# A block inverse that starts from the identity instead of from its first level

## The diff under test

VectorE no longer writes the first level into X by a second product per key bank, and no longer adds the identity. ScalarE copies the identity into X: once at its program's start and then in each round just ahead of the squares of the last chunk pair, once the products of the last chunk that read X have been issued and are complete. VectorE then copies the odd columns of U into X under a new mask for level 0, with the instruction that the later levels use. GpSimd's two products that made DB0 go. The constants grow by one full mask of 512 columns less the old one of 64 (3,012 to 3,460 columns of four bytes on 128 partitions).

```diff
-    cols.append(((j // 2 == i // 2) & (j % 2 == 0) & (i % 2 == 1)) * 1.0)
-    for lv in range(1, LEVELS):
+    for lv in range(LEVELS):
...
-NCONST = 2 * P + C + C + (LEVELS - 1) * HALF + C + 4
+NCONST = 2 * P + C + LEVELS * HALF + C + 4
...
         @block.scalar
         def _(act):
             act.wait_ge(s["ld_const"], 16 * n_const)
+            def clear_inverse():
+                act.activation(X[:, :].rearrange("p b c i -> p (b c) i"), eye.unsqueeze(1).broadcast_to([P, BB * NC, C]),
+                               ACT.Copy).then_inc(s["eye_c"], 1)
+
+            clear_inverse()
             for t in range(NT):
...
                 for c in range(1, NC, 2):
                     i = c // 2
+                    if c == NC - 1 and R.nxt:
+                        for b in range(BB):
+                            wait_full(act, R, "vn", (NC - 1) * BB + b)
+                        clear_inverse()
                     bank, _ = wait_full(act, R, "o", i)
...
                 for i in range(4):
...
-                    dve.scalar_tensor_tensor(U[:, b, c4], src, -1.0, DB[:, b, c4, :], ALU.mult, ALU.mult)
-                    dve.scalar_tensor_tensor(X[:, b, c4], src, -1.0, DB0[:, b, c4, :], ALU.mult, ALU.mult
+                    dve.scalar_tensor_tensor(U[:, b, c4], src, -1.0, DB[:, b, c4, :], ALU.mult, ALU.mult
                                              ).then_inc(s["u_c"], 1)
                 if last is not None:
                     scale_o(last, 3)
...
-                over_all = eye.unsqueeze(1).broadcast_to([P, BB * NC, C])
-                x_all = X[:, :].rearrange("p b c i -> p (b c) i")
-                dve.tensor_tensor(x_all, x_all, over_all, ALU.add).then_inc(xs, 1)
+                dve.wait_ge(s["eye_c"], R.at(1, 0, 1))
+                into_odd(0, flat(U)).then_inc(xs, 1)
                 if last is not None:
                     gated(last, 3)
...
+            def into_odd(lv, src):
+                n = 1 << lv
+                def odd(t):
+                    return t.rearrange("p (q d n) -> p q d n", d=2, n=n)[:, :, 1, :]
+                dve.memset(carry[:, 1:2], 0.0)
+                return dve.copy_predicated(odd(flat(X)), masks[lv].rearrange("p (q n) -> p q n", n=n).bitcast(I32), odd(src))
...
-            def first_level(R, b):
-                pool.wait_ge(s["dec_pool"], R.at(5 + b + 1, 9, 9))
-                pool.tensor_tensor(DB0[:, b, :, :], DB[:, b, :, :], first_mask.unsqueeze(1).broadcast_to([P, NC, C]),
-                                   ALU.mult).then_inc(s["dec_pool"], 1)
```

More of the change, by code:

```diff
@@ L150, in build @@
         DB = sb("DB", [P, BB, NC, C])
-        DB0 = sb("DB0", [P, BB, NC, C])
         U = sb("U", [P, BB, NC, C])
@@ L191, in build @@
         eye = cst[:, 2 * P:2 * P + C]
-        first_mask = cst[:, 2 * P + C:2 * P + 2 * C]
-        masks = [cst[:, 2 * P + 2 * C + HALF * n:2 * P + 2 * C + HALF * (n + 1)] for n in range(LEVELS - 1)]
+        masks = [cst[:, 2 * P + C + HALF * n:2 * P + C + HALF * (n + 1)] for n in range(LEVELS)]
         causal = cst[:, NCONST - 4 - C:NCONST - 4]
@@ L249, in build @@
         scs = flat(z)[:, 0:1024].rearrange("p (k h b c) -> p k h b c", k=2, h=HQK, b=B)
-        gw = [t for buf in (DB, DB0, Dm) for t in (flat(buf, S)[:, 0, :], flat(buf, S)[:, 1, :])]
+        gw = [t for buf in (DB, U, Dm) for t in (flat(buf, S)[:, 0, :], flat(buf, S)[:, 1, :])]
         resets = flat(P1, S)[:, 1, :]
@@ L727, in decays @@
                 par = 0 if R.head else 1 - R.par
-                act.wait_ge(s["dec_pool"], R.at(1, 9, 9))
+                act.wait_ge(s["dec_pool"], R.at(1, 7, 7))
                 act.activation(ed[:, :, :], ed[:, :, :], ACT.Exp).then_inc(s["dec_small"], 1)
@@ L735, in decays @@
                 for b in range(BB):
-                    act.wait_ge(s["dec_pool"], R.at(3 + 2 * b, 9, 9))
+                    act.wait_ge(s["dec_pool"], R.at(3 + 2 * b, 7, 7))
                     act.activation(Dm[:, b, :, :], Dm[:, b, :, :], ACT.Exp).then_inc(s["dec_act"], 1)
@@ L971, in begin @@
             def begin(R, last=None):
-                dve.wait_ge(s["dec_pool"], R.at(0, 9, 9))
+                dve.wait_ge(s["dec_pool"], R.at(0, 7, 7))
                 for i in range(4):
@@ L1008, in invert @@
                     done = [wait_full(dve, R, "p2", (lv, b))[1] for b in range(BB)]
[L1009 to L1016, removed]
+                    into_odd(lv, flat(ps_p2)).then_inc(xs, 1)
                     dve.wait_ge(xs, R.at(1 + 2 * lv, 0, 11))
@@ L1132, in decay @@
                                        ALU.subtract).then_inc(s["dec_pool"], 1)
-                    pool.wait_ge(s["dec_pool"], R.at(2 + 2 * b, 9, 9))
+                    pool.wait_ge(s["dec_pool"], R.at(2 + 2 * b, 7, 7))
                     pool.tensor_tensor(Dm[:, b, :, :], Dm[:, b, :, :], causal.unsqueeze(1).broadcast_to([P, NC, C]),
@@ L1229, in _ @@
                 with_beta(HEAD, b)
-            for b in range(BB):
-                first_level(HEAD, b)
             lengths(HEAD)
@@ L1246, in body @@
                         with_beta(R, c - 3)
-                    elif R.nxt and c > 4:
-                        first_level(R, c - 5)
                 if R.nxt:
```

## The computation

```python
g = jnp.cumsum(g.reshape(Bq, H, NC, CHUNK), axis=-1)
decay = jnp.where(tril, jnp.exp(g[..., :, None] - g[..., None, :]), 0.0)
M = jnp.where(stril, jnp.einsum('bhncd,bhnmd->bhncm', k_beta, k) * decay, 0.0)
T = jax.scipy.linalg.solve_triangular(eye + M, jnp.broadcast_to(eye, M.shape), lower=True)
v_c = jnp.einsum('bhnij,bhnjd->bhnid', T, v_beta)
k_cumdecay = jnp.einsum('bhnij,bhnjd->bhnid', T, k_beta * jnp.exp(g)[..., None])
```

## The kernel as it stood

| what | value |
|---|---|
| median of the runs | 2588.58 us |
| the profiled execution: its own time, its span | 2588.13 us, 2586.3 us |
| PE busy | 2430.3 us (94%) |
| DVE / ACT / POOL busy | 1670.5 / 1493.0 / 1809.1 us |
| chain that ended last, by engine | PE 62%, DVE 31%, issue 4%, ACT 1%, DMA 1% |
| DVE L981, first level of X, 128 instructions of 128x256 | 53.1 us |
| DVE L989, identity added, 32 instructions of 128x1024 | 70.8 us, 2213 ns each |
| DVE L980, U, 128 instructions of 128x256 | 54.1 us |
| DVE L1015, masked copy of later levels, 128x512 | 160 instructions, 702 / 729 / 1319 ns (least, median, most) |

### Its profile

How to read it: one execution, slowest core, us unless ns; L and a number is a source line. 1 busy time by engine, 2 the same in 40 slices (tenths; PEclk the granted TensorE clock), 3 DMA queues, 4 the chain that set the end, 5 groups by cost and what they waited for, 6 DMA issues and landing times.

```text
span 2586.3 us, 102174 instructions
## 1 busy us (share of the span) xinstructions
PE 2430.3 (94%) x44496; PEld 1880.6 (73%) x44496; DVE 1670.5 (65%) x2955; ACT 1493.0 (58%) x3237; POOL 1809.1 (70%) x1837
## 2 busy tenths in 40 slices
PE   4899999999999999999999999999999999999899
PEld 3677777777777777777777777777777777777544
DVE  6676666667766766667666666676667666765422
ACT  2765565665656656656556566665565666655211
POOL 2787777778877777788777777787777777877300
PEclk8899999999999999999999999999999999999999
DMA  3111111111111101111111101111111111111100
GB/s 112 42 29 35 38 33 25 26 42 29 37 35 37 38 17 34 33 42 29 35 38 34 26 25 42 30 37 35 38 38 20 31 33 42 29 36 27 37 27 17
DMA packets 71051, 89.94 MB, mean 35 GB/s; under 512 B 16720, under 2 KB 39376, under 8 KB 70480
## 3 DMA queue, kind: packets, MB, share of 16 engines
q1 hardware_dynamic: 70608, 83.40, 12.7%
HBM read 78.30 MB, written 5.08 MB: 32 GB/s over the span
## 4 chain that ended last, share of the span: by engine, by line
PE 62%; DVE 31%; issue 4%; ACT 1%; DMA 1%; DVEq 1%; POOL 0%; POOLq 0%; SPq 0%; ACTq 0%
PE ps_two L427 9%; DVE cacc L919 9%; PE ps_two L625 9%; DVE XW L1004 6%; PE ps_p L565 5%; DVE XW L1015 4%; PE ps_p L443 3%; PE ps_state L591 3%; PE ps_two L615 3%; PE ps_p L439 3%; PE ps_two L419 3%; DVE hT L1074 2%; PE ps_p L457 2%; DVE Vn L1034 2%; PE ps_p L573 2%
## 5 line engine op out<-in xcount | busy, mean ns | idle before, releaser
L1157 POOL TENSOR_TENSOR Sd<-St,el 128x512 f32<-128x512 f32 x192 | 201.3, 1048 | 508.7 <-ACT eg L731 410.5
L1195 POOL TENSOR_SCALAR hT<-idx_s,lutb 128x134 f32<-128x134 int32 x480 | 355.4, 743 | 27.1
L1034 DVE TENSOR_SCALAR Vn<-ps_p,bR 128x128 f32<-128x128 f32 x512 | 165.4, 349 | 265.8 <-PE ps_p L538 179.3
L807 ACT ACTIVATE Xs<-XW 64x512 f32<-64x512 f32 x320 | 201.1, 628 | 186.2 <-DVE XW L1015 177.6
L919 DVE SCALAR_TENSOR_TENSOR cacc<-ps_two,cw,cacc 128x1022 f32<-128x1022 f32 (+2 forms) x192 | 243.1, 1266 | 41.8 <-ACT cacc L705 31.4
L919 DVE SCALAR_TENSOR_TENSOR cacc<-ps_state,cw,cacc 128x1022 f32<-128x1022 f32 (+2 forms) x192 | 244.4, 1273 | 38.0 <-ACT cacc L705 24.1
L407 PE MATMUL ps_state<-xnT,w_qkv 128*128 128x256 f32 x1024 | 256.9, 394 | 5.9 <-DVEq L924 5.9
L407 PE MATMUL ps_two<-xnT,w_qkv 128*128 128x256 f32 x1024 | 255.0, 392 | 0.0
L439 PEld LDWEIGHTS ps_p<-XW,U 64*64 64x64 f32 x5120 | 170.1, 136 | 112.0 <-issue 111.7
L427 PE MATMUL ps_two<-xnT,w_z 128*128 128x512 f32 x512 | 244.9, 611 | 0.8
L439 PE MATMUL ps_p<-XW,U 64*64 64x64 f32 x5120 | 189.5, 222 | 52.4 <-DVE XW L1004 49.5
(11 more groups left out here) (165 smaller groups left out, 6248.4 us busy)
## 6 DMA issues: line engine op xcount, KB each, us to landing
qg<-g_scratch SPq DMA_DIRECT2D x64, 512.0 KB, 7.5
g_st<-g_scratch SPq DMA_DIRECT2D x64, 256.0 KB, 5.8
w_qkv<-in_wqkvz SPq DMA_DIRECT2D x16, 512.0 KB, 3.8
w_z<-in_wqkvz SPq DMA_DIRECT2D x16, 256.0 KB, 3.1
w_o<-in_wout SPq DMA_DIRECT2D x16, 256.0 KB, 2.7
idx_s<-in_idx SPq DMA_DIRECT2D x32, 67.0 KB, 1.8
fw_scratch<-looked_up SPq DMA_DIRECT2D x32, 67.0 KB, 1.7
Kg<-in_x SPq DMA_DIRECT2D x2, 1024.0 KB, 6.1
```

The source lines that it names most:

```text
L807: act.activation(Xs[(1 - a) * C:(2 - a) * C], X[a * C:(a + 1) * C, 1], ACT.Copy).then_inc(s["x_c"], 1)
L1034: dve.tensor_scalar(Vn[:, cur, b], bank[:, 0:P], bR[:, R.par, b, c:c + 1], None, ALU.mult).then_inc(done, 1)
L1157: pool.tensor_tensor(Sd[:, :, :, :], St[:, c % 2, :, :, :], el[:, R.par, :, :, c].unsqueeze(3).broadcast_to([P, BB, RATIO, P]), ALU.mult). ...
L1195: m = pool.tensor_scalar(slots[k], idx_s[:, :], float(k), lutb[:, k:k + 1], ALU.is_equal, ALU.mult)
```

## A guess before measuring

TensorE's order was taken to set the end of each round's begin, leaving 0.3 us to gain in each of 31. The sum was 2588.6 - 9.3 + 2.5 = 2581.8 us, predicted as 2582 us, range 2575 to 2588.

## Measured

Change in run time: -0.25%.

The changed kernel took 2581.61 us, the median of 11 runs from 2580.61 to 2585.44; the kernel before took 2589.59 us beside it (11 runs, 2586.29 to 2590.91). The ratio is 0.9975, with a 95% interval of 0.9967 to 0.9983: 8 us, or a quarter of a per cent, faster. The changed kernel's runs lie in two groups, six from 2580.61 to 2581.61 us and five from 2583.69 to 2585.44 us; the median is the highest of the lower group, so differences of one or two microseconds between medians say little here.

The account below looks back on a forecast made before the run.

Parts of the forecast that it names:

- the sum: Whole kernel: 2588.6 us before, minus 9.3 us for the rounds, plus 2.5 us at the start, giving 2581.8 us.
- the step that named it: Round's begin: TensorE's turn of the old result waits for VectorE's scaling; TensorE can use only 0.3 us a round.
- The 9.3 us of the rounds: Round's begin: TensorE's queue is free at about 1337.85, the turn started at 1338.15; 0.3 us gained, 31 times.
- The 1.4 us that VectorE gives up a round: Round's begin: four products of X, about 0.35 us each, leave VectorE's queue ahead of the scaling; TensorE can use little.
- The identity's addition and GpSimd's products: In each round: the 2.25 us addition lies behind the scaling, GpSimd's two products lie in slack.
- ScalarE's copy of the identity in each round: In each round: about 1.1 us, falling into ScalarE's idle time before the last squares.
- The masked copy of U: Round's begin, behind the scaling: replaces the identity's 2.25 us addition and takes perhaps 1.3 us.
- The rival outcome: Copy of U's odd columns takes 5 us, second output product 1.5 us late each round: about 2628 us; slower, chance 0.05.
- The start: Before ScalarE's square roots: larger constants and first identity copy cost 2 us, perhaps 1.3 us more; taken as 2.5 us.
- the table load: Program's start on ScalarE: a load may move behind the first identity copy, costing perhaps 1.3 us more.
- The estimate for the transfers: Program's start: constants grow by 229 KB, about 0.9 us at the rate at which the input came.

## Afterwards

### Why the prediction came out right

The forecast was 2582 us; 2581.61 us were measured. That the two agree to 0.4 us is in part luck: a gain of 6.8 us had been forecast and 8.0 us were measured, but the kernel before came out at 2589.59 us instead of the 2588.6 us from which the sum started, and the measured median lies at the edge of a gap of 2 us between two groups of runs. The main cause of the win is one wait of TensorE, and the step that named it held: four VectorE products stood ahead of the scaling that TensorE's turn waits for in each round's begin, and TensorE could use only what was left after its own transposes, 0.3 us a round. Measured: the turn follows the transposes by 0.44 us instead of 0.74 us, 33 waits and 11.7 us are gone from the turns, and the rounds are shorter by 10.4 us, 9.4 of them in this distance. With the four products put back the kernel took 2594.14 us and its rounds their old length to 0.3 us. With two of the four put back it took 2583.03 us, and its rounds grew by 0.4 us: the loss sets in only where VectorE is later than TensorE's queue, as the sum assumed.

**The 9.3 us of the rounds**, 31 times 0.30 us read from one begin, held: over all 31 begins the distance from the transposes to the turn shrank by 9.4 us. The rounds as a whole became 10.4 us shorter. The 1.0 us more lies elsewhere, 0.65 us of it in the last round, which had been 0.45 us longer before than in the kernel with the four products back; that part was not forecast and its cause stays open.

**The 1.4 us that VectorE gives up a round** were not counted as gain in the forecast, and rightly. VectorE shed 49.5 us of busy time in all, about six times what the kernel won, because TensorE's order ended last behind it: its transposes held the turn back until 0.5 us after the scaling. The Trainium skill, "TensorE: Matmul & The Clock Gate", section "Step-by-step: what each phase is for", says that matmuls stay in program order and that only weight loads are pulled ahead; the trace agrees: the turn's input was ready at 1334.36, and the turn still came at 1334.88, behind the four transposes issued ahead of it.

**The identity's addition and GpSimd's products** were said to lie where nothing waits for them. With the four products back and these two gone, the rounds were as long as before, so the addition was rightly put at nothing. With GpSimd's products back the kernel took 2583.63 us, its rounds about 1 us longer up to the stretch where the clock differed: small, as said, but perhaps not nothing.

**ScalarE's copy of the identity in each round** was expected in idle time. It ran from 1328.09 to 1329.15, and the squares behind it began at 1329.17; the scaling that depends on them was not late.

**The masked copy of U** was sized wrong: 1.3 us was said, and its median was 1952 ns. The one copy beside which no GpSimd product ran did take 1.33 us; what had been left out is that the copy comes behind a GpSimd product in progress (last section). That cost nothing, as the gating behind it (VectorE's product of the turned result with z) ended at 1337.10, when TensorE had only just begun the first output product at 1337.07; it is the second one, 1.7 us on, whose bank the gating frees. The rival outcome, a masked copy of 5 us that would delay the outputs in every round, did not come about.

**The start**, up to the first masked copy of level 1, was taken as 2.5 us and came to 2.7 us, but by terms that balanced, which is luck. The delay at the square roots was 3.97 us: 1.6 us by the transfers, where 0.9 us had been estimated; 1.06 us by the copy; and 1.28 us by the table load, which was counted as a mere possibility and did occur. The estimate for the transfers was sound all the same: in the five kernels with the larger constants they ended at 18.16 to 19.20 us, against 17.59 us in the one trace before, 1.0 us later on average, and the changed kernel's trace is the latest of the five. With the copy behind the roots these began at 18.75 us, without copy or table load ahead of them. Then about 1.3 us came back on the way to level 1. 0.33 us is the product behind the last U. Most of the rest lies in stretches where TensorE's clock happened to be higher, 0.90 of full speed instead of 0.88 in the first 70 us and 0.83 instead of 0.77 from 70 to 100 us: the 16 projection records that start at 62.05 us took 5.15 us, where they had taken 5.89 us from 57.87 us on. Three other kernels, the changed one with VectorE's four, VectorE's last two or GpSimd's products put back, had the same start. With a clock of 0.77 from 70 to 100 us two of them reached level 1 at 98.5 and 99.2 us, and the third, with 0.89, at 96.6 us. So the start costs 1.3 to 3.9 us against the one trace before (95.3 us), by the execution, and the 2.7 us of this trace are one draw of it.

On the table load, the Trainium skill, "ScalarE: Activation LUTs", section "Table sets: the hidden batching unit", says that cheap functions such as copy are in every set of tables; the trace agrees, as the copy behind the square roots ran without a load of its own. A copy put first had a load at 0.72 us and a second one behind it, ahead of the square roots. To such a load the Trainium skill, "ScalarE: Activation LUTs", section "What ACT_TABLE_LOAD costs", gives about 1283 ns and a drain of about 1380 ns on top, 2.66 us for a switch of sets. The load took 1.28 us here, but no drain shows: the roots started 1.30 us after the copy's end, and the measurement decides.

### What to carry to other kernels

Before counting what leaves an engine's queue, find who waits for it and when that engine could be there by itself: the gain is the smaller of two distances, how much earlier the result comes (0.77 us here) and how long the waiting engine would otherwise have stood idle (0.30 us), and neither is the 1.4 us of work that VectorE gave up. It pays to read that from the start times of both engines in one stretch, since the fixed part of a program that a change also touches (constants, a first use of a function) can eat a quarter of a win of this size. Place the first cheap ScalarE function behind the one that needs a table, so that the load falls into the wait for data.

### What was not expected of the hardware

The masked copy's time depends on more than its size. At 128x512 it took 0.70 to 0.75 us out of PSUM at levels 2 to 5 and 1.30 us at level 1, where it writes runs of two elements. Out of SBUF, at level 0, it took 1325 to 2425 ns, with a median of 1952 ns in the changed kernel, 2404 ns with four products back and 1514 ns with two back, though the instruction was the same. What differs is how far GpSimd had come with the product that it was running when the copy began. Both engines in one round, with two products back, in the changed kernel and with four products back:

```profile
1335.54 1.27 POOL L1177 TENSOR_TENSOR qg<-qg,kq 128x512 f32<-128x512 f32 x1
1336.49 1.51 DVE L1025 COPY_PREDICATED XW<-cst,U 128x512 f32<-128x512 int32 x1 [0.28 <-DVE on L1077]
```

```profile
1334.12 1.28 POOL L1171 TENSOR_TENSOR qg<-qg,kq 128x512 f32<-128x512 f32 x1
1334.64 1.95 DVE L1019 COPY_PREDICATED XW<-cst,U 128x512 f32<-128x512 int32 x1
```

```profile
1342.19 1.27 POOL L1173 TENSOR_TENSOR qg<-qg,kq 128x512 f32<-128x512 f32 x1
1342.25 2.40 DVE L1021 COPY_PREDICATED XW<-cst,U 128x512 f32<-128x512 int32 x1
```

GpSimd's product went on for 0.32, 0.76 and 1.21 us after the copy's start, and each time the copy ended 1.19 us after the product. Of the 160 copies of level 0 in the changed kernel and its four variants, 153 began with more than 0.25 us of a GpSimd product to go, and all of them ended 1.18 to 1.21 us after that product; the one beside which none ran took 1.33 us. The identity's addition before, also with both inputs in SBUF, ranged from 1227 to 2309 ns and ended 1.08 to 1.09 us after such a product in 31 of 32 rounds. The Trainium skill, "Trainium Architecture — The Big Picture", section "What this means for kernel authors", says that VectorE and GpSimd share a pair of ports to SBUF under an exclusive lock. The trace agrees: VectorE's instruction lasts as if it began only when GpSimd's product was over. In these kernels the two engines' phases shifted along with other changes; none moved GpSimd's products alone.
